# Scores masked into SBUF, stages of one-head attention reordered, a dense layer's centring folded into its weights, and a last combination spread over three engines

### What is the reference?

```
# layers 0 and 1: 16 heads of width 8
score = q @ k.T / sqrt(8); score = masked(score) (+ bias in layer 1)
out = softmax(score) @ v @ Wo + bo
# layer 1, feed-forward: weights are ternary, F = 512
h = gelu(x @ absmean(W_fc).T)
h = (h - mean(h)) * rsqrt(var(h) + 1e-5) * ln_w + ln_b
out = h @ absmean(W_proj).T
# layer 2: one head of width 128, with the routing of its experts behind it
xp, yp = relu(x @ W.T + b), relu(y @ W.T + b)
att = softmax(masked(xp @ yp.T)); out = att @ y
# layer 3, feed-forward: each token's two experts, combined at the end
out = w0 * rows[expert0] + w1 * rows[expert1]
# everywhere
x = x + tanh(gate) * out
```

### What was edited?

Sixteen-head attention writes the masked scores to a new SBUF tile, `s1`; the maximum and the centring read it, and the score banks are free once the masking has run. The dense layer multiplies the output weights by the gate and subtracts their mean over F once, adds the gated shift to x on GpSimd, turns h as it leaves the Gelu, and applies the inverse root in the residual; its loop is unrolled. One-head attention computes the projected context on ScalarE instead of VectorE and orders the attention and routing stages otherwise on the three engines. The last combination scales one row on ScalarE, adds it on GpSimd, adds the other on VectorE, and stores every four tiles; its statistics, which nothing read, and the separate store phase are gone.

```diff
+        s1 = ph.sb("s1", [P, G, HG * S])
...
-                reused(pe, s["s2_ready"], t)
+                reused(pe, s["masked"], t)
...
+                reused(dve, s["s2_ready"], t)
                 if side is None:
-                    at = scored.rearrange("p g (h k) -> p g h k", k=S)
-                    V.tensor_tensor(at, at, neg[:, t, :].unsqueeze(1).unsqueeze(1).broadcast_to([P, G, HG, S]), ALU.add
-                                    ).then_inc(s["masked"], 1)
+                    V.tensor_tensor(s1[:, :, :].rearrange("p g (h k) -> p g h k", k=S), scored.rearrange("p g (h k) -> p g h k", k=S),
+                                    neg[:, t, :].unsqueeze(1).unsqueeze(1).broadcast_to([P, G, HG, S]), ALU.add).then_inc(s["masked"], 1)
                 else:
                     dve.wait_ge(s["side_ready"], t + 1)
-                    V.scalar_tensor_tensor(out=scored, in0=side_buf[:, t % SIDE, :, :], scalar=2.0, in1=scored,
+                    V.scalar_tensor_tensor(out=s1[:, :, :], in0=side_buf[:, t % SIDE, :, :], scalar=2.0, in1=scored,
                                            op0=ALU.mult, op1=ALU.add).then_inc(s["masked"], 1)
 
...
-                V.tensor_reduce(mx[:, :].rearrange("p (g h) -> p g h", g=G), scored.rearrange("p g (h k) -> p g h k", k=S), AX.X, ALU.max
+                V.tensor_reduce(mx[:, :].rearrange("p (g h) -> p g h", g=G), s1[:, :, :].rearrange("p g (h k) -> p g h k", k=S), AX.X, ALU.max
                                 ).then_inc(s["max_ready"], 1)
...
-                V.tensor_tensor(s2[:, :, :].rearrange("p (g h) k -> p g h k", g=G), scored.rearrange("p g (h k) -> p g h k", k=S),
+                V.tensor_tensor(s2[:, :, :].rearrange("p (g h) k -> p g h k", g=G), s1[:, :, :].rearrange("p g (h k) -> p g h k", k=S),
...
+def combine_and_store(nc, core, name, r, out):
+    GROUP = 4
+    NG = NT // GROUP
+    with Phase(nc, name) as ph:
+        got = ph.sb("got", [P, 2, NT, D])
+        part = ph.sb("part", [P, NT, D])
+        rows_arrived = [ph.sem(f"rows_arrived{g}") for g in range(NG)]
+        scaled, added, x_ready, stored = ph.sem("scaled"), ph.sem("added"), ph.sem("x_ready"), ph.sem("stored")
         block = ph.ctx.enter_context(nc.Block())
 
         @block.sync
         def _(sp):
-            sp.dma_start(flat(out).rearrange("(n p) d -> p n d", p=P), core.x[:, :, :]).then_inc(stored, 16)
-            sp.wait_ge(stored, 16)
+            tiles = r.rows_out.rearrange("(k n p) d -> k p n d", k=2, p=P)
+            for g in range(NG):
+                at = slice(g * GROUP, (g + 1) * GROUP)
+                for k in (1, 0):
+                    sp.dma_start(got[:, k, at, :], tiles[k, :, at, :]).then_inc(rows_arrived[g], 16)
+            x_tiles = flat(out).rearrange("(n p) d -> p n d", p=P)
+            for g in range(NG):
+                at = slice(g * GROUP, (g + 1) * GROUP)
+                sp.wait_ge(x_ready, (g + 1) * GROUP)
+                sp.dma_start(x_tiles[:, at, :], core.x[:, at, :]).then_inc(stored, 16)
+            sp.wait_ge(stored, 16 * NG)
+
+        @block.scalar
+        def _(act):
+            for t in range(NT):
+                if t % GROUP == 0:
+                    act.wait_ge(rows_arrived[t // GROUP], 32)
+                nc.scalar.activation(part[:, t, :], got[:, 1, t, :], ACT.Copy, scale=r.weight[:, 1, t:t + 1]).then_inc(scaled, 1)
+
+        @block.gpsimd
+        def _(pool):
+            for t in range(NT):
+                pool.wait_ge(scaled, t + 1)
+                pool.tensor_tensor(core.x[:, t, :], core.x[:, t, :], part[:, t, :], ALU.add).then_inc(added, 1)
+
+        @block.vector
+        def _(dve):
+            for t in range(NT):
+                if t % GROUP == 0:
+                    dve.wait_ge(rows_arrived[t // GROUP], 32)
+                dve.wait_ge(added, t + 1)
+                nc.vector.scalar_tensor_tensor(out=core.x[:, t, :], in0=got[:, 0, t, :], scalar=r.weight[:, 0, t:t + 1], in1=core.x[:, t, :],
+                                               op0=ALU.mult, op1=ALU.add).then_inc(x_ready, 1)
...
-                reused(pool, s["hn_ready"], t - 1)
+                reused(pool, s["x_ready"], t - 1)
                 pool.tensor_tensor(rs[:, k, :], ve[:, k, :], half[:, :], ALU.pow).then_inc(s["rs_ready"], 1)
 
-            def step(t, k):
-                root(t + 2, k)
-            steps(pool, step)
+            @for_tile
+            def shifted(t, k):
+                pool.wait_ge(s["shift_ready"], 1)
+                pool.wait_ge(s["xn_ready"], t + 1)
+                pool.tensor_tensor(core.x[:, t, :], core.x[:, t, :], shift[:, :], ALU.add).then_inc(s["x_shifted"], 1)
+
+            for t in range(-3, NT + 1):
+                root(t + 2, t % 2)
+                shifted(t + 2, t % 2)
 
...
-                last = nc.tensor.matmul(ps_y[0][0:1, 0:D], lnb[:, f:f + 1], q_proj[:, f, :], start=(f == 0), stop=(f == FC - 1))
+                last = nc.tensor.matmul(ps_y[0][:, 0:D], lnb[:, f:f + 1].broadcast_to([P, P]), q_proj[:, f, :], start=(f == 0), stop=(f == FC - 1))
             last.then_inc(s["shift_ps"], 1)
+            pe.wait_ge(s["gated"], 1)
+            for f in range(FC):
+                last = nc.tensor.matmul(ps_y[1][:, 0:D], ones[:, :], w_out[:, f, :], start=(f == 0), stop=(f == FC - 1))
+            last.then_inc(s["col_ps"], 1)
             pe.wait_ge(s["shift_ready"], 1)
+            pe.wait_ge(s["folded"], 1)
 
...
-                    nc.tensor.matmul(ps_y[k][:, :], hT[:, k, f * P:(f + 1) * P], w_out[:, f, :], start=(f == 0), stop=False)
-                nc.tensor.matmul(ps_y[k][:, :], core.ones[:, :], shift[:, :], start=False, stop=True).then_inc(s["y_ps"], 1)
-
-            def step(t, k):
...
-                reused(act, s["hn_ready"], t - 1)
+                reused(act, s["hT_ps"], t - 1)
+                reused(act, s["bn_ready"], t - 1)
...
+            dve.wait_ge(s["quantised"], 3)
+            V.tensor_scalar(w_out[:, :, :], w_out[:, :, :], core.gates[:, gate:gate + 1], None, ALU.mult).then_inc(s["gated"], 1)
             dve.wait_ge(s["shift_ps"], 1)
-            V.tensor_copy(shift[:, :], ps_y[0][0:1, 0:D]).then_inc(s["shift_ready"], 1)
+            V.tensor_scalar(shift[:, :], ps_y[0][:, 0:D], core.gates[:, gate:gate + 1], None, ALU.mult).then_inc(s["shift_ready"], 1)
+            dve.wait_ge(s["col_ps"], 1)
+            dve.wait_ge(s["gated"], 1)
+            V.scalar_tensor_tensor(out=w_out[:, :, :], in0=ps_y[1][:, 0:D].unsqueeze(1).broadcast_to([P, FC, D]), scalar=-1.0 / F, in1=w_out[:, :, :],
+                                   op0=ALU.mult, op1=ALU.add).then_inc(s["folded"], 1)
 
...
-            def inner(t, k):
-                dve.wait_ge(s["rs_ready"], t + 1)
-                reused(dve, s["hT_ps"], t - 1)
-                V.tensor_scalar(hn[:, k, :], h[:, k, :], mv[:, k, 0:1], rs[:, k, :], ALU.subtract, ALU.mult).then_inc(s["hn_ready"], 1)
 
             @for_tile
             def residual(t, k):
                 dve.wait_ge(s["y_ps"], t + 1)
-                V.scalar_tensor_tensor(out=core.x[:, t, :], in0=ps_y[k][:, :], scalar=core.gates[:, gate:gate + 1],
+                dve.wait_ge(s["rs_ready"], t + 1)
+                dve.wait_ge(s["x_shifted"], t + 1)
+                V.scalar_tensor_tensor(out=core.x[:, t, :], in0=ps_y[k][:, :], scalar=rs[:, k, :],
                                        in1=core.x[:, t, :], op0=ALU.mult, op1=ALU.add).then_inc(s["x_ready"], 1)
                 dve.wait_ge(s["x_ready"], t + 1)
                 dve.wait_ge(s["w_in"], 64)
                 V.bn_stats(core.bn[:, t, :], core.x[:, t, :]).then_inc(s["summed"], 1)
 
-            def step(t, k):
-                inner(t + 1, 1 - k)
-                normalise(t + 3, 1 - k)
-                residual(t - 1, 1 - k)
-                variance(t + 2, k)
-            steps(dve, step)
+            for t in range(-3, NT + 1):
+                normalise(t + 3, (t + 1) % 2)
+                residual(t - 1, (t - 1) % 2)
+                variance(t + 2, t % 2)
...
             for i in range(-3, NSTEP + 2):
                 scores(i + 1)
-                router.turn(pe, i - 1, ps_r)
                 project_context(i + 3)
+                router.positions(pe, i - 2, ps_l[:, 256:512])
                 turn_p(i)
                 turn_x(i + 2)
-                router.logits(pe, i - 1, ps_l)
                 values(i)
                 project(i + 2)
-                router.positions(pe, i - 1, ps_l[:, 256:512])
+                router.logits(pe, i - 1, ps_l)
+                router.turn(pe, i, ps_r)
             router.totals(pe, ps_l[:, 256:512])
...
+            def context(c):
+                if not is_step(c):
+                    return
+                act.wait_ge(s["c_ps"], c + 1)
+                reused(act, s["s_ps"], c - 1)
+                nc.scalar.activation(yp[:, c % 2, :], ps_c[:, :], ACT.Relu, bias=b[:, :]).then_inc(s["yp_ready"], 1)
...
-                router.turned(act, i - 1, ps_r)
                 turned(i)
```

(59 more changed lines are left out.)

### What did one profiled run look like?

The page is one execution under the profiler, slowest core; times in us unless marked ns, Lnnn a source line. Parts: engine busy times, 40 slices in busy tenths (PEclk is TensorE's granted clock), DMA queues, the critical chain, the costliest instruction groups (busy, mean ns, idle before and its releaser), DMA issues. The chain is left out here.

```text
span 1785.0 us, 36467 instructions
## 1 busy us (share of the span) xinstructions
PE 1256.5 (70%) x11820; PEld 1002.5 (56%) x11820; DVE 1010.2 (57%) x3037; ACT 676.2 (38%) x1574; POOL 771.3 (43%) x1000
## 2 busy tenths in 40 slices
PE   3888864918886897554189970288889854999980
PEld 2666653906665564334178770156666643888860
DVE  3886751258887666555322227768877841444435
ACT  2765541307885343323033330145554421222220
POOL 1344554517773113634334440145777762333330
PEclk9997876958998899865599995699999976999995
DMA  4322103633331002001267743100000002222205
GB/s 125 110 88 84 57 14 109 181 114 96 108 108 37 1 0 61 16 25 34 69 193 202 196 140 97 37 2 2 16 17 16 18 26 77 71 64 76 60 26 141
DMA packets 155861, 129.96 MB, mean 73 GB/s; under 512 B 21162, under 2 KB 133564, under 8 KB 155712
## 3 DMA queue, kind: packets, MB, share of 16 engines
q1 hardware_dynamic: 144448, 106.98, 21.0%
q0 software_dynamic: 11264, 21.07, 3.5%
HBM read 89.77 MB, written 40.57 MB: 73 GB/s over the span
## 5 line engine op out<-in xcount | busy, mean ns | idle before, releaser
L1284 POOL DMA_INDIRECT l_rows_out<-l3e_y,l3e_target x80 | 77.8, 973 | 175.7 <-DVE l3e_y L1271 163.5
L1238 ACT ACTIVATE l3e_sT<-l3e_ps_h 128x256 f32<-128x256 f32 x160 | 61.5, 384 | 177.7 <-PE l3e_ps_h L1208 148.9
L1284 POOL DMA_INDIRECT l_rows_out<-l2e_y,l2e_target x80 | 77.8, 973 | 114.2 <-DVE l2e_y L1269 94.4
L1257 DVE TENSOR_TENSOR l3e_hT<-l3e_sT,l3e_ps_h 128x256 f32<-128x256 f32 x160 | 67.4, 421 | 99.1 <-ACT l3e_sT L1238 97.4
L1235 ACT ACTIVATE l2e_hT<-l2e_ps_h,l2e_b 128x256 f32<-128x256 f32 x160 | 66.2, 474 | 109.0 <-PE l2e_ps_h L1203 98.4
L1207 PE MATMUL l3e_ps_h<-l3e_xT,l3e_w 128*128 128x256 f32 x320 | 100.9, 397 | 4.9 <-DVE l3e_xT L1248 0.6
L1000 POOL DMA_INDIRECT l_rows_in<-l2a_rt_rows,l2f_slot x64 | 62.8, 981 | 79.7 <-ACT l2a_rt_rows L855 62.3
L1208 PE MATMUL l3e_ps_h<-l3e_xT,l3e_w 128*128 128x256 f32 x320 | 96.2, 383 | 0.0
L1217 PE MATMUL l2e_ps_y<-l2e_w,l2e_hT 128*128 128x128 f32 x640 | 78.4, 276 | 0.0
L1203 PE MATMUL l2e_ps_h<-l2e_xT,l2e_w 128*128 128x256 f32 x320 | 77.6, 386 | 0.7 <-DVE l2e_xT L1248 0.6
L1217 PE MATMUL l3e_ps_y<-l3e_w,l3e_hT 128*128 128x128 f32 x640 | 78.0, 275 | 0.0
(11 more groups left out here) (528 smaller groups left out, 3703.7 us busy)
## 6 DMA issues: line engine op xcount, KB each, us to landing
l2e_w<-in_L_ffn_w SPq DMA_DIRECT2D x80, 256.0 KB
l1a_side<-in_fside_Bx16xSxS SPq DMA_DIRECT2D x32, 512.0 KB, 3.6
l0e_w<-in_L_ffn_w SPq DMA_DIRECT2D x32, 256.0 KB
l_rows_in<-l0a_fill_rows SPq DMA_DIRECT2D x14, 528.0 KB, 2.7
l_rows_out<-l0a_fill_rows SPq DMA_DIRECT2D x12, 512.0 KB
l3e_w<-in_L_ffn_W SPq DMA_DIRECT2D x24, 256.0 KB
l2e_rows<-l_rows_in SPq DMA_DIRECT2D x40, 132.0 KB
l3e_rows<-l_rows_in SPq DMA_DIRECT2D x40, 132.0 KB
```

Of the source, the lines that this page charges most:

```text
L1238: nc.scalar.activation(sT[:, f % 2, :], ps_h[f % 2][:, 0:CHUNK], act_func).then_inc(s_ready, 1)
L1257: nc.vector.tensor_tensor(hT[:, b, f, :], sT[:, f % 2, :], ps_h[2 + f % 2][:, 0:CHUNK], ALU.mult).then_inc(h_ready, 1)
L1284: pool.indirect_dma_start(out=r.rows_out, out_offset=bass.IndirectOffsetOnAxis(ap=target[:, c % 2, a:a + 1], axis=0), in_=y[:, c % 2, a, : ...
```

### How fast was the old version?

| | before |
|---|---|
| time, median of 3 runs | 1782.3 us |
| lowest of the runs | 1779.3 us |
| the profiled execution's own time | 1786.81 us |
| its span | 1785.0 us |
| TensorE, VectorE, ScalarE, GpSimd busy | 70%, 57%, 38%, 43% |
| mean granted TensorE clock | 0.853 |
| sixteen-head attention of layer 0 begins | 27.7 us |
| sixteen-head attention of layer 1 begins | 387.4 us |
| dense layer begins | 570.8 us |
| one-head attention begins | 698.1 us |
| last combination's loads are issued from | 1745.3 us |

### What did the forecast say?

Each of four stages was given its own bound, as VectorE's wait for GpSimd's root in the dense layer. 1782.3 - 18.5 (dense) - 15 (last combination) - 7 (sixteen heads) - 4 (one head) = 1737.8, so 1738 us, within 1712 to 1764.

### Faster or slower?

Run time went down by 3.6%.

The changed kernel takes 1718.2 us (median of nine runs, 1712.7 to 1724.8), the kernel before 1782.5 us in the same comparison. The ratio is 0.9635, with a 95% interval from 0.9616 to 0.9654. That is 64 us less, where 45 were forecast, and inside the range of 1712 to 1764. One run of the kernel before, at 3175 us, was disturbed: the ratio leaves it out, and without it the median of the kernel before is 1782.4 us. The profiled execution of the changed kernel took 1712.4 us, with a span of 1710.6 us at a granted clock of 0.86 (before: 1785.0 us, 0.85).

The account below looks back on a forecast made before the run.

Parts of the forecast that it names:

- The dense layer: Dense layer: TensorE takes over the pace from VectorE, 3.41 to about 2.75 us a tile, 2.5 us more set-up; net -18.5 us.
- The last combination: Last combination and store: shared over three engines, GpSimd's add sets about 0.5 us a tile, 16 to 17 us; net -15 us.
- the one-head stage: One-head attention and routing: choosing leaves the residual-to-scatter chain, the turn holds back next scores; nearly cancelling, 4 us gained.
- the sixteen-head stages: Sixteen-head attention, layers 0 and 1: earlier release of score banks takes back part of the score waits, 5 and 2 us.
- The strongest way to the other side: One-head turn blocks TensorE 4 us a step, adding 40 us and more; dense layer keeps its pace; 1800 us; slower: 0.03.

### Why was the prediction right in direction and 20 us too high?

The forecast was 1738 us and the kernel takes 1718 us. Two of its terms were too small, one was right, and one was half right. That the sum came out no further off is not luck of opposite errors: the two large misses, 17 us in one-head attention and 4 to 9 us in the dense layer, both point the same way, and the sixteen heads' 2 to 6 us the other.

**The main cause: two stages whose pace was set by a chain between engines, and not by any engine's amount of work.** Of the 64 us gained, the dense layer gives 22 to 27, the one-head stage 21 to 29, and the last combination 16. Each is shown by a kernel of its own. With the dense layer's change alone the kernel went to 0.988 of the kernel before (stage 127.3 to 102.7 us). With the one-head stage alone put back, the changed kernel went from 1718 to 1743 us, on another chip, and from 0.9635 to 0.980 of the kernel before (stage 170.6 to 192.8 us). With only the sixteen-head stages and the last combination changed it went to 0.989, and 16.1 us of that lay behind the last combination's first load. The three parts come to 1.2, 1.65 and 1.1%, 4.0% together, against 3.65% for the whole, which is within their intervals.

**The one-head stage was the step that failed.** The prediction took choosing out of the chain from residual to scatter, then said that the turn now at the end of TensorE's step would hold back the next scores, that "these nearly cancel", and put down 4 us. It was worth 21 us. A step fell from 17.5 to 12.8 us, 33.4 us over the seven steps from the first to the last cast of slots, less 11.3 us for a longer fill. Each step is a chain, and choosing with its prefix is 3.4 us of VectorE's work. Before, it stood between the residual (753.2 us in one step) and the statistics (758.4 us) that ScalarE's rows and the turn wait for. Now the statistics follow the residual at once, and choosing runs (728.0 to 731.4 us in one step) while ScalarE makes the rows (727.9 us), TensorE turns them (730.0 us) and computes the next scores (730.9 us). The exchange that the prediction named did happen: VectorE's wait for logits, 25.8 us between first and last cast, became a wait for scores of 9.6 us. Over the whole stage with its fill the two went from 26.8 to 1.6 us and from 4.0 to 29.2 us, which is as even as the prediction said. But most of the wait for scores lies in the fill, which comes once, and a step does not get longer by it. So what failed is "nearly cancel" as a statement on the step: choosing's 3.4 us left the chain seven times between the casts, an estimate of 24 of the 33.4 us from those rows, while the turn held back nothing that was not idle before. The prediction priced neither side, though the wait for logits could be read from the trace of before.

Two more waits between the casts fell and were missed altogether. The first is VectorE's wait for the projected context, 9.5 us, which sat in VectorE's order behind the next scores and ahead of the residual. It went with the new order alone too, which leaves that pass on VectorE, so the order made it and not the pass's place on VectorE. The second is 15.0 us of waits ahead of the residual, up to 3.9 us each, for sums that TensorE's records show as finished. With the order of every engine as before and only the scatters issued after the last slots, those waits vanished and a step fell from 17.5 to 15.6 us, 13.7 us over the seven steps. So they need the scatters that GpSimd issues while the stage runs. In the changed kernel none is left between first and last cast, though it issues scatters there. A later start of the scatters does not explain that: the new order without ScalarE's part starts them an iteration later as well and kept 12.1 us of these waits. Why they are gone stays open. That kernel still took 13.4 us a step, so the larger part of the gain is the shorter chain.

**The dense layer: the mechanism was right, the size of two terms was not.** The prediction said that a tile's 3.41 us were VectorE's, which waits 0.83 us for GpSimd's root and only then normalises the next x, and that TensorE would take over after the change. That is what the runs show. With the shift matmul dropped alone, 0.48 us less TensorE work a tile, the mean pitch was 3.37 us (3.32 before) and the kernel took 1784.6 us, 7 us more than the kernel before on the same chip. With the root out of VectorE's chain the pitch became 2.48 us, and VectorE now waits 0.47 us a tile for h. The Trainium skill ("Trainium Kernel Development and Optimization", section Performance Expectations) calls matmul busy time "a bad metric for how close a kernel is to roofline", because matmuls are pipelined. The roofline was not measured here, but this trace shows the same number misleading about the pace: TensorE was busy for 93.3 of 98 us of the old loop and was not the limit of its settled part.

The tile was forecast at 2.75 us and takes 2.48. The forecast took 2.70 us for TensorE's own tile, the distance from the turn of x to the shift matmul in a loop that TensorE did not bound. Without VectorE's root in the way, the turn of h starts 0.11 us after the turn of x (0.16 before), the product for h 0.52 us after that (0.59), and the next turn 0.89 us after the output product's start (0.99 to the shift matmul before). These handovers make the 0.22 us; that they were waits on other engines is argued, not isolated. The set-up was forecast at 2.5 us more and came to 1 us (from the stage's first instruction to the first turn, 14.1 us before and 15.2 after; 15.6 and 15.7 in the two other executions with this dense layer). From the first turn to the last, 31 tiles took 102.8 us before and 75.9 us after: 26.9 us less, with about 1 more ahead of it and about 1.5 less behind it, which makes the stage's 27.4. About 3 us of that go with the clock of this one execution, which is luck: TensorE's granted clock was at 1.00 from its first turn, while from the first turn to 600 us it was 0.70 in the kernel before, and 0.79 and 0.78 in those two other executions, where the 31 tiles took 78.2 and 78.7 us and the stage 102.7 and 103.1 us. The gain to expect is so 24 us, still more than the 18.5 forecast.

**The last combination was sized rightly**: 15 us forecast, 15.8 us measured. Four tiles take 1.8 us on GpSimd, the slowest of the three engines, so about 0.45 us a tile, near the 0.5 us assumed. From VectorE's first instruction to the issue of the last store it is 15.7 us instead of 23.8, near the 16 to 17 forecast; the rest is an earlier start (5.0 instead of 6.5 us behind the first load) and a shorter end (3.2 us from the issue of the last store instead of 9.4).

**The sixteen-head stages were half right.** Seven us were forecast. Layer 0 gained about 3 to 5, although the wait for scores, which was to shrink, stood at 22.9 us after 23.2. The prediction's own reading, that most of that wait is TensorE's order, was the better part of it, and which wait gave the few us was not isolated. Layer 1 gained nothing and may have lost up to 2 us: its wait for scores fell from 2.3 to 0.6 us, while the centring, now with both inputs in SBUF, went from 1215 to 1326 ns, 3.5 us over 32 tiles.

**The strongest way to the other side came in its mechanism and not in its cost.** It had the turn blocking TensorE for 4 us in each step and the kernel at 1800 us. The turn did hold TensorE, for 5.6 to 5.9 us in each of the six steps between the casts, while it waited for ScalarE's rows. This added nothing, since TensorE had stood idle for longer in the old order, 22.5 us ahead of the turn and 42.7 us ahead of the positions. VectorE's wait for scores was 2.5 us at its longest between first and last cast.

### What carries over to other kernels?

An engine that looks 95% busy may still not set the pace: look at the one place in a period where each engine waits. If the busiest engine waits even briefly for another, work taken from it comes back as waiting, as 0.44 of 0.48 us did here. When a change swaps one wait for another, add up the rows of all the waits inside one period of the loop before calling the swap even, since a changed order moves waits that the edit never mentions. An engine that is held where it would have been idle anyway costs nothing, as TensorE's 5.6 us ahead of the turn here. Count the longer fill against the shorter step: here 33 us from a shorter step cost 11 us of fill, because the stage has only eight steps. Before a difference between two profiled executions is called a gain, look at a stage whose code is the same in both and at the granted clock in it: here such a stage moved by 6.9 us.

### What did the hardware show that was not expected?

**Scatters issued by GpSimd go with long waits between other engines.** VectorE waited 3.5 to 3.9 us, four times in the one-head stage of the kernel before, for sums of TensorE that the records show as done, and the profile names the releaser remote. The waits came while GpSimd issued indirect transfers, 0.97 us each at a distance of 1.28 us. With the same instructions and no transfer being issued, in one execution, there was not one such wait, against 12.5 to 15.0 us in each of the five kernels with the old order and the scatters beside it. With the new order they were gone in one kernel (none) and not in another (12.1 us), both with scatters being issued. What carries the delay inside the chip, and when it strikes, stays open, since no run here looked at it.

**A VectorE instruction with both inputs in SBUF is slower beside GpSimd.** The centring of 128x1024 elements took 1211 to 1226 ns with one input in PSUM, in both layers. With both in SBUF it took 1222 ns on average in layer 0 (at most 1359), and in layer 1, where GpSimd's additions of 2.37 us run beside it, this (min/median/max ns, first and last start, of the changed kernel):

```profile
L562 DVE TENSOR_TENSOR l1a_s<-l1a_s,l1a_mx x32: 1215/1276/2161, 400.2 to 557.4; 128x1024 f32<-128x1024 f32 x32
```

The Trainium skill (GPSIMD Engine Reference, section 1, Specifications) says that GpSimd contends with VectorE instructions that have two SBUF inputs. The trace agrees in kind, with 0.11 us on average and 0.95 us at most for this instruction.
